# Softmax exponentials written over the scores in PSUM and normalised from there into SBUF

**Trace summary.** The page is one execution under the profiler, slowest core; times in us unless marked ns, Lnnn a source line. Parts: engine busy times, 40 slices in busy tenths (PEclk is TensorE's granted clock), DMA queues, the critical chain, the costliest instruction groups (busy, mean ns, idle before and its releaser), DMA issues.

```text
span 804.0 us, 15086 instructions
## 1 busy us (share of the span) xinstructions
PE 736.5 (92%) x5378; PEld 683.2 (85%) x5378; DVE 608.0 (76%) x1677; ACT 562.3 (70%) x1425; POOL 297.0 (37%) x447
## 2 busy tenths in 40 slices
PE   3689899999999999999999999999999999998776
PEld 3568798989888989988889998988898998888776
DVE  4778868697786868788686869778686878868630
ACT  3477786877768677777868687776867777785821
POOL 3280442523343342423343352334334242332323
PEclk9889999999999999999999999999999999999888
DMA  7533343433234343423344343323444342324000
GB/s 230 134 89 89 87 118 94 118 74 97 61 95 115 95 124 94 98 70 94 81 101 118 94 124 76 93 61 95 113 94 124 94 103 68 93 63 114 1 14 13
DMA packets 76259, 74.65 MB, mean 93 GB/s; under 512 B 10918, under 2 KB 75143, under 8 KB 76183
## 3 DMA queue, kind: packets, MB, share of 16 engines
q1 hardware_dynamic: 75606, 73.16, 36.3%
q10 hardware_dynamic: 576, 0.52, 0.3%
HBM read 14.02 MB, written 4.19 MB: 23 GB/s over the span
## 4 chain that ended last, share of the span: by engine, by line
DVE 40%; PE 24%; ACT 19%; issue 6%; POOL 4%; SPq 1%; DMA 0%; POOLq 0%; ACTq 0%; DVEq 0%
ACT probs L765 8%; DVE neg_max L664 8%; DVE probs L676 7%; PE g_ps L836 6%; PE g_ps L838 5%; PE g_ps L837 5%; DVE pt_lo L612 5%; DVE ot_lo L612 3%; DVE v L588 3%; DVE inv_sums L674 3%; ACT xt L751 3%; ACT L765 2%; PE g_ps L888 2%; ACT pt_hi L797 2%; ACT h L772 2%
## 5 line engine op out<-in xcount | busy, mean ns | idle before, releaser
L765 ACT ACTIVATE probs<-sp_ps,neg_max 128x333 f32<-128x333 f32 x256 | 138.5, 541 | 140.7 <-DVE neg_max L664 139.1
L664 DVE TENSOR_REDUCE neg_max<-sp_ps 128x1 f32<-128x333 f32 x256 | 126.0, 492 | 69.1 <-PE sp_ps L864 67.6
L612 DVE TENSOR_TENSOR pt_lo<-sp_ps,pt_hi 128x384 fp32r<-128x384 f32 x256 | 140.4, 548 | 16.6 <-ACT pt_hi L797 14.9
L875 PE MATMUL sp_ps<-ident,probs 128*128 128x128 f32 (+1 forms) x768 | 131.1, 280 | 16.3 <-DVE probs L676 15.3
L864 PE MATMUL sp_ps<-k_full,q_full 128*128 128x334 f32 x512 | 133.1, 342 | 5.3 <-DMA q_full<-q_stage 5.3
L797 ACT ACTIVATE pt_hi<-sp_ps 128x384 fp32r<-128x384 f32 x256 | 124.8, 488 | 17.3 <-PE sp_ps L875 14.7
L875 PEld LDWEIGHTS sp_ps<-ident,probs 128*128 128x128 f32 (+1 forms) x768 | 90.9, 144 | 45.4 <-DVE probs L676 39.2
L676 DVE TENSOR_SCALAR probs<-probs,inv_sums 128x333 f32<-128x333 f32 x256 | 119.9, 468 | 9.0
L888 PE MATMUL g_ps<-pt_hi,v 128*128 128x256 f32 (+1 forms) x384 | 109.2, 313 | 0.0
L888 PE MATMUL g_ps<-pt_lo,v 128*128 128x256 f32 (+1 forms) x384 | 98.3, 283 | 0.0
L864 PEld LDWEIGHTS sp_ps<-k_full,q_full 128*128 128x128 f32 x512 | 79.8, 194 | 5.8 <-issue 5.8
(11 more groups left out here) (124 smaller groups left out, 2002.2 us busy)
## 6 DMA issues: line engine op xcount, KB each, us to landing
q_full<-q_stage SPq DMA_DIRECT2D x252, 128.0 KB, 2.9
k_full<-k_stage SPq DMA_DIRECT2D x128, 167.0 KB, 3.1
x_in<-in_x SPq DMA_DIRECT2D x16, 256.0 KB
rows<-in_x SPq DMA_DIRECT2D x16, 256.0 KB, 3.2
out<-rows SPq DMA_DIRECT2D x32, 128.0 KB, 2.0
c_in<-in_ctx SPq DMA_DIRECT2D x16, 77.0 KB
rows<-in_L_xattn_Wkv SPq DMA_DIRECT2D x2, 512.0 KB, 5.4
wfc_in<-in_L_ffn_W_fc SPq DMA_DIRECT2D x1, 1024.0 KB, 9.0
```

What stands on the lines that cost most here:

```text
L612: nc.vector.tensor_tensor(lo, source, hi.bitcast(F32), ALU.subtract).then_inc(split_sem, 1)
L664: nc.vector.tensor_reduce(neg_max[:, s % 4:s % 4 + 1], sp_ps[n % SHARED][:, 0:KEYS], AX.X, ALU.max, negate=True).then_inc(max_ready, 1)
L765: nc.scalar.activation(probs[s % 2][:, :], sp_ps[n % SHARED][:, 0:KEYS], ACT.Exp, bias=neg_max[:, s % 4:s % 4 + 1], accum_out=sums[:, s:s ...
L875: last = nc.tensor.transpose(sp_ps[n % SHARED][0:KROWS[c], c * P:(c + 1) * P], probs[n % 2][:, c * P:c * P + KROWS[c]], ident[:, :])
```

**Starting point.**

- median of 3 runs: 807.38 us (806.72 to 808.64)
- the profiled execution: 805.79 us, span 804.0 us
- TensorE (PE) busy: 736.5 us, 92%
- VectorE (DVE) busy: 608.0 us, 76%
- ScalarE (ACT) busy: 562.3 us, 70%
- GpSimd (POOL) busy: 297.0 us, 37%
- mean granted TensorE clock: 0.979 of full speed
- chain that ended last: DVE 40%, PE 24%, ACT 19%, issue 6%, POOL 4%
- of it, by line: Exp (L765) 8%, maximum (L664) 8%, scaling (L676) 7%, low part (L612) 5%

**Reference program.**

```python
lat = _layernorm(latents, ln_lat_w, ln_lat_b)          # 16 x 256 x 256
med = _layernorm(x, ln_media_w, ln_media_b)            # 16 x 77 x 256
q = lat @ Wq
k = concat(lat @ Wk, med @ Wk); v = concat(lat @ Wv, med @ Wv)
sim = jnp.einsum('bhid,bhjd->bhij', qh, kh) * scale    # 256 x 333 for a head
attn = jax.nn.softmax(sim, axis=-1)
out = jnp.einsum('bhij,bhjd->bhid', attn, vh)
...
x = x + tanh(g_xattn) * (out @ Wo)
h = gelu(fake_quant_lora(_layernorm(x), W_fc)); x = x + tanh(g_ffn) * fake_quant_lora(h, W_proj)
```

**Modification.** ScalarE's Exp writes its result into the PSUM bank that held the scores, instead of into the SBUF buffer `probs`. VectorE's scaling reads that bank and writes `probs`, instead of reading and writing `probs`. No semaphore and no other instruction changes.

```diff
@@ VectorE
                         nc.vector.reciprocal(inv_sums[:, s:s + 1], sums[:, s:s + 1]).then_inc(vector_self, 1)
                         dve.wait_ge(*own())
-                        nc.vector.tensor_scalar(probs[s % 2][:, :], probs[s % 2][:, :], inv_sums[:, s:s + 1], None,
+                        nc.vector.tensor_scalar(probs[s % 2][:, :], sp_ps[n % SHARED][:, 0:KEYS], inv_sums[:, s:s + 1], None,
                                                 ALU.mult).then_inc(p_ready, 1)
@@ ScalarE
                         act.wait_ge(max_ready, tok.due(max_ready))
-                        nc.scalar.activation(probs[s % 2][:, :], sp_ps[n % SHARED][:, 0:KEYS], ACT.Exp,
-                                             bias=neg_max[:, s % 4:s % 4 + 1], accum_out=sums[:, s:s + 1]).then_inc(exp_ready, 1)
+                        unit = sp_ps[n % SHARED][:, 0:KEYS]
+                        nc.scalar.activation(unit, unit, ACT.Exp, bias=neg_max[:, s % 4:s % 4 + 1], accum_out=sums[:, s:s + 1]).then_inc(exp_ready, 1)
```

**After the run.** Change in run time: +1.2%.

The changed kernel takes 815.89 us (median of 4 runs, 814.75 to 818.77) against 807.05 us for the kernel before (median of 4, 803.83 to 808.64). The ratio is 1.012, with a 95% interval of 1.0078 to 1.0162: slower by some 9 us. The mean granted clock is the same in both profiles, 0.979.

What follows compares the result with a forecast made beforehand. The prediction took VectorE, in step with ScalarE, to bound the kernel around the change. It summed 807 + 19 - 17 to some 809 us, leaned to 807 because TensorE and waits for Exp absorb part, and gave a range of 798 to 816.

Steps and rivals of the forecast that it cites:

- Where the path runs: Steps around the change: VectorE bounds them in step with ScalarE; 12 of 16 scalings of a row in the chain.
- The price of a scaling: VectorE's scaling reading PSUM: about 0.49 us from its start to the next instruction, 0.10 us more, 19 us on the path.
- The stalls: Scalings held up beside GpSimd's SBUF work: 18 us of stalls in all should vanish, giving 16 to 18 us back.
- The Exp: ScalarE's Exp writing PSUM: taken as unchanged; 0.03 us either way on 8 places of a row would be 4 us.
- +19 us against -17: Whole kernel: longer scalings add 19 us, vanished stalls remove 17; some 809 us, leaning to 807 as slack absorbs part.
- The forecast's path to 817 us on the slow side: Slower case: the stall is absorbed before the feed-forward stage, giving 817 us; chance of slower 0.38.

**Why the prediction was half right, and where it went wrong.**

**The main cause.** The scaling of the probabilities lost a fast rate that it had out of SBUF and does not have out of PSUM. Its undisturbed duration rose from 396 to 566 ns, and the time goes with some 10 or 11 of the 16 in a batch row: with the scaling cut to 167 of its 333 columns, so that it took 392 ns, the changed kernel ran in 787.9 us instead of 815.9, so this term costs 28 us. Losing the stalls that went with the fast rate gave 20.4 us back. Writing the Exp to PSUM alone gained nothing and seems to cost 1.5 us (808.3 us against 806.8, ratio 1.0019 with 0.9999 to 1.004). That 28 - 20.4 + 1.5 gives the loss (9.1 us, 8.8 measured in the comparison of the two kernels) is no test of the three terms: they are the differences between neighbours in a row of four kernels.

**Where the path runs: right in the main.** VectorE was said to bound the steps around the change, with 12 of the 16 scalings of a row in the chain. Counted from 405.37 to 451.26 us, exactly one row, the chain of the kernel before passes through 11. The measured sensitivity is 10 to 11: the 28 us over 16 rows, at 0.174 us a scaling, or the same from the length of a row (46.53 us against 44.64).

**The price of a scaling: the step that failed.** It was taken to be 0.10 us, "about 0.49 us" after the change, because the maximum reads the same 128x333 scores from PSUM in 492 ns. That was the wrong yardstick: measured were 0.17 us and 0.566. The trace of before had the signs. This is a scaling there with the two instructions that follow it (start, duration), and two subtractions from PSUM of different widths (mean ns behind the busy time):

```profile
408.61 0.40 DVE L676 TENSOR_SCALAR probs<-probs,inv_sums 128x333 f32<-128x333 f32 x1
408.92 0.50 DVE L664 TENSOR_REDUCE neg_max<-sp_ps 128x1 f32<-128x333 f32 x1
409.33 0.55 DVE L612 TENSOR_TENSOR pt_lo<-sp_ps,pt_hi 128x384 fp32r<-128x384 f32 x1
```

```profile
L612 DVE TENSOR_TENSOR pt_lo<-sp_ps,pt_hi 128x384 fp32r<-128x384 f32 x256 | 140.4, 548 | 16.6 <-ACT pt_hi L797 14.9
L612 DVE TENSOR_TENSOR ot_lo<-g_ps,ot_hi 64x256 fp32r<-64x256 f32 x128 | 53.3, 417 | 4.5 <-ACT ot_hi L802 2.5
```

128 columns more take 131 ns more (the narrower one has 64 partitions), 1.02 ns a column, so 333 columns need about 340 ns. Yet the next instruction started 0.31 us after the scaling, against 0.41 after the maximum over as many columns. The scaling had to be running faster than one column at a time. The run with 167 columns gives the price out of PSUM: 166 columns fewer saved 566 - 392 = 174 ns, 1.05 ns a column. If that is the plain rate everywhere, the maximum has a fixed part of 492 - 349 = 143 ns and the scaling one of 566 - 349 = 217, and at two columns at a time the scaling would take 217 + 349 / 2 = 392 ns (396 measured). All that a slower rate costs is the other half, 0.17 us. The term was 12 x 16 x 0.10 = 19 us; with 0.17 it is 33, and 28 were measured.

**Whether PSUM itself is the cost: no.** With the exponentials in an SBUF buffer of three runs of 111 columns with gaps, which the scaling wrote as one run of 333, it took 561 ns and the kernel 819.9 us (ratio 1.0157). Reading PSUM adds 5 ns to that duration. The Trainium skill, in VectorE: DVE Perf Modes, under "Why PSUM operands drop a tier", says that the fast mode needs both of VectorE's SBUF read ports and that any operand in PSUM leaves fp32 at the plain rate; under "Mode 2×_2P" it asks for outer dimensions that are even, or equal on both sides. The durations of 396, 566 and 561 ns agree with both.

**The stalls: right in kind, a little larger than said.** 16 to 18 us were to come back, and 20.4 did, give or take some 2 us. This is the distance between two kernels whose undisturbed scaling is nearly equally long, one with the fast rate and its stalls (Exp alone in PSUM, median 397 ns, mean 462, 808.3 us), one without (167 columns out of PSUM, mean 392 ns, 787.9 us). VectorE spends (462 - 392) x 256 = 17.9 us less on the scaling in the second, and 17 of that are stalls. The rest has a candidate in the same quarrel the other way round: an instruction of GpSimd's second layer norm, 32 times in the kernel, took 629 ns on average in the first of these two kernels and 554 in the second, 2.4 us in all. Whether that makes up the difference wasn't tried by itself. That the stalls belong to the fast rate is shown: the SBUF-to-SBUF scaling at the plain rate began 0.54 us into the same 1.6 us GpSimd subtraction as the stalled one and took 0.56 us instead of 1.27. That GpSimd is what stalls it rests on the timeline, where the stalled scaling ends 0.19 us after GpSimd's subtraction; no run took that subtraction away. The Trainium skill says so in SBUF — State Buffer, "Who interferes with whom": in a 2-port mode VectorE and GpSimd block each other for a whole instruction, outside it not at all with one SBUF input. The runs agree.

**The Exp: nearly right, for a reason not given.** It was taken as unchanged, with 4 us either way. Its record became 29 ns shorter (541 to 512), as the Trainium skill's ScalarE: Activation LUTs, "Step-by-step: what each stage is for", would have it (PSUM is the quicker destination). But the next work waits for the read of the row sums. That starts some 0.43 us after the Exp in both kernels, and in every fourth step 0.09 us later when the Exp writes PSUM. One of these late reads in each row stands in the chain, and the row is 0.10 us longer (45.99 against 45.89), which accounts for the 1.5 us.

**The balance.** The forecast set +19 us against -17 and leaned to no change, 807 us. The measured terms are +28, -20.4 and +1.5. The forecast's path to 817 us on the slow side, a stall absorbed in slack, is not what happened: the stall was recovered in full, and it was the price that was too low. That 815.9 us comes so near to those 817 is luck.

**What to carry to other kernels.**

Moving a VectorE operand between SBUF and PSUM can change the rate of the instruction, and a duration from another operation on the same data doesn't price it; compare the distance from its start to that of the next with the cost of a column elsewhere in the trace, and where it is too short (here 0.31 us for 333 columns of 1.02 ns), a fast rate is at stake. The fast rate and its stalls beside GpSimd came as a pair in these kernels: count both, by the minimum and the mean of the group (395 and 468 ns here), before giving one up. A shorter ScalarE record gained nothing where the successor waits for the read of the accumulator.

**What the runs showed of the hardware that was not expected.**

- Counted at 1.05 ns a column, a scaling with a scalar per partition has about 217 ns beside its columns out of PSUM (566 ns for 333 columns, 392 for 167). Out of SBUF at the plain rate it is nearly as long (561 ns). A maximum over the same 333 columns has about 143 (492 ns).
- The fast rate can be lost without leaving SBUF: a source of three runs of 111 columns with gaps, written as 333 without, took 561 ns instead of 396.
- The Exp ends 29 ns earlier when it writes PSUM (512 against 541), with the read of its sums no earlier. In the three kernels that write it into PSUM, 63 of 256 reads, always in the fourth step of four, start 0.52 us after the Exp instead of 0.43; in the two that write SBUF, none does. The cause of that is open.
